# Attention ticks with the maximum first, stores and loads moved, and a new order of the first output sum, in a fused attention + MoE layer

## What was changed

Four things. (1) In VectorE's tick the maximum of block t stands ahead of the normalization of block t-1. (2) The store of a row tile (`xs<-xrow`) gets a token of its own, RW, four half steps ahead of RS; the reads of V in its transposed layout (VL) are issued by GpSimd's queue, not SyncE's. (3) In chunk 0 of the second part, OUT takes the down projection's eight blocks ahead of attention's four (`out_part`). (4) The last chunk's ticks are spread over 44 half steps, not 30, so that they reach into OUT, and the loads and the router behind them are placed 6 to 17 half steps later.

```diff
--- before.py
+++ after.py
@@ -37,6 +37,12 @@
     return ("OUT", c, (r - 16) // 12, (r - 16) % 12)
 
 
+def out_part(c, b):
+
+
+    return (b + 4) % 12 if c == 0 else b
+
+
 def step_block(m):
     k, c, a, b = step_kind(m)
     if k == "V":
@@ -45,7 +51,7 @@
         return 8 + a
     if k == "UP":
         return 24 + a
-    return 40 + 12 * a + b
+    return 40 + 12 * a + out_part(c, b)
 
 
 def first_use(m):
@@ -54,9 +60,7 @@
 
 
 def first_step(m):
-    if m < NA_STEPS:
-        return m % 24
-    return NA_STEPS + (m - NA_STEPS) % 40
+    return min(x for x in range(m + 1) if step_block(x) == step_block(m))
 
 
 def wslot_of(m):
@@ -122,6 +126,8 @@
             put(b, ("LNa", k))
             put(b + 1, ("LNb", k))
             put(b + 2, ("LNc", k))
+            if LNSEQ[k][0] == "R":
+                put(b + 2, ("RW", LNSEQ[k][1]))
             put(b + 3, ("XT", k, 0))
             put(b + 4, ("XT", k, 1))
             if LNSEQ[k][0] == "R":
@@ -135,7 +141,7 @@
         for ts in range(4):
             put(48 * c + 16 + 5 + 2 * ts, ("VL", 4 * c + ts))
         for t in range(19):
-            h = 48 * (c + 1) + 1 + (t if c < 3 else (30 * t) // 19)
+            h = 48 * (c + 1) + 1 + (t if c < 3 else (22 * t) // 9)
             put(h, ("AT", c, t))
 
     for c in range(4):
@@ -143,9 +149,9 @@
         for ts in range(4):
             if c == 0:
                 put(hb - 9 + ts, ("XRL", ts))
-                put(hb + 27 + ts // 2, ("OTL", ts))
-                put(hb + 28 + ts, ("XB", ts))
-                put(hb + 34 + ts, ("XBB", ts))
+                put(hb + 39 + ts // 2, ("OTL", ts))
+                put(hb + 41 + ts // 2, ("XB", ts))
+                put(hb + 51 + ts // 2, ("XBB", ts))
             else:
                 put(hb - 40 + 4 * ts, ("XRL", 4 * c + ts))
                 put(hb + 2 + 2 * ts, ("OTL", 4 * c + ts))
@@ -159,15 +165,15 @@
                          + [x for x in slots[2 * NM - 1] if x[0] == "PS"])
 
     ho = 2 * NA_STEPS + 32
-    put(ho + 1, ("BL",))
-    put(ho + 2, ("RT1",))
-    put(ho + 10, ("RK",))
-    put(ho + 11, ("RT2",))
-    put(ho + 16, ("RS2", 0))
-    put(ho + 20, ("RS2", 1))
-    put(ho + 30, ("RM",))
-    put(ho + 31, ("RT3",))
-    put(ho + 33, ("G", 0), ("G", 1))
+    put(ho + 9, ("BL",))
+    put(ho + 9, ("RT1",))
+    put(ho + 16, ("RK",))
+    put(ho + 17, ("RT2",))
+    put(ho + 24, ("RS2", 0))
+    put(ho + 29, ("RS2", 1))
+    put(ho + 36, ("RM",))
+    put(ho + 37, ("RT3",))
+    put(ho + 39, ("G", 0), ("G", 1))
     put(ho + 46, ("GU", 0))
     put(ho + 50, ("GD", 0))
     put(ho + 52, ("SU", 0, 0), ("SU", 0, 1))
@@ -583,13 +589,15 @@
                 elif kind == "LNc":
                     if 4 <= tok[1] < 30:
                         xl(tok[1] + 2)
-                elif kind == "RS":
+                elif kind == "RW":
                     t = tok[1]
                     k = LNPOS[("R", t)]
                     E.wait_ge(a_xh, k + 1)
                     E.wait_ge(v_xl, k + 1)
                     E.dma_start(out=xs[128 * t:128 * t + 128, :],
                                 in_=xrow[:, 2048 * (k % 2):2048 * (k % 2) + 2048]).then_inc(s_rx[k % 2], 16)
+                elif kind == "RS":
+                    t = tok[1]
                     x_ready(E, "R", t)
                     E.dma_start(out=sxT[t], in_=xrt[:, 2048 * (t % 2):2048 * (t % 2) + 2048]).then_inc(s_sx[t % 2], 16)
                 elif kind == "VS":
@@ -598,17 +606,6 @@
                     E.wait_ge(v_v, u + 1)
                     E.dma_start(out=svt[4 * c + ts][:, 1024 * hf:1024 * hf + 1024],
                                 in_=vst[:, 1024 * ts:1024 * ts + 1024]).then_inc(s_vs[ts], 16)
-                elif kind == "VL":
-                    t = tok[1]
-                    ts = t % 4
-                    E.wait_ge(s_vs[ts], 32 * (t // 4 + 1))
-                    if t >= 4:
-                        E.wait_ge(t_o, 4 * (t - 4) + 4)
-
-                    for j in range(8):
-                        src = bass.AP(svt.tensor, t * 262144 + 2048 * j, [[128, 16], [16384, 16], [1, 128]])
-                        E.dma_start(out=vpv[j:j + 121:8, 2048 * ts:2048 * ts + 2048].rearrange(
-                            "p (v x) -> p v x", v=16), in_=src).then_inc(s_vl[ts], 16)
                 elif kind == "AT":
                     c, t = tok[1], tok[2]
                     if t >= 3 and (t - 3) % 4 == 3:
@@ -700,6 +697,17 @@
                     E.wait_ge(a_sd, n + 1)
                     E.tensor_tensor(rwd[:, 4096 + o:5120 + o], rsd[:, o:o + 1024], rwd[:, o:o + 1024],
                                     ALU.subtract).then_inc(g_sd, 1)
+                elif kind == "VL":
+                    t = tok[1]
+                    ts = t % 4
+                    E.wait_ge(s_vs[ts], 32 * (t // 4 + 1))
+                    if t >= 4:
+                        E.wait_ge(t_o, 4 * (t - 4) + 4)
+
+                    for j in range(8):
+                        src = bass.AP(svt.tensor, t * 262144 + 2048 * j, [[128, 16], [16384, 16], [1, 128]])
+                        E.dma_start(out=vpv[j:j + 121:8, 2048 * ts:2048 * ts + 2048].rearrange(
+                            "p (v x) -> p v x", v=16), in_=src).then_inc(s_vl[ts], 16)
                 elif kind == "G":
                     i = tok[1]
                     E.wait_ge(v_id, 1)
@@ -816,7 +824,8 @@
                 if h == 1:
                     mm.then_inc(t_w, 1)
 
-            def out_half(m, c, hf, ks, h):
+            def out_half(m, c, hf, pos, h):
+                ks = out_part(c, pos)
                 if h == 0:
                     w_ready(m)
                     if ks >= 4 and hf == 0:
@@ -825,6 +834,7 @@
                 for ts in (2 * h, 2 * h + 1):
                     if ks == 0:
                         E.wait_ge(s_ol[ts], 16 * (c + 1))
+                    if pos == 0:
                         if hf:
                             E.wait_ge(v_ev, 8 * c + ts + 1)
                         else:
@@ -837,8 +847,8 @@
                             s_h = hT_v[:, 0, i, 128 * ts:128 * ts + 128]
                             s_l = hT_v[:, 1, i, 128 * ts:128 * ts + 128]
                         mm = triple(ps[ts][:], s_h, s_l, wcol(m, False, 512 * k2, 512), wcol(m, True, 512 * k2, 512),
-                                    ks == 0 and k2 == 0, ks == 11 and k2 == 1)
-                    if ks == 11 and ts < 3:
+                                    pos == 0 and k2 == 0, pos == 11 and k2 == 1)
+                    if pos == 11 and ts < 3:
                         mm.then_inc(t_out, 1)
                 if h == 1:
                     mm.then_inc(t_w, 1)
@@ -1069,6 +1079,10 @@
 
             def tick(c, t):
                 g = 16 * c + t
+                if t < 16:
+                    E.wait_ge(t_s, g + 1)
+                    E.tensor_reduce(ats[:, 12 * (g % 2):12 * (g % 2) + 4], p4[:].rearrange("p (b f) -> p b f", b=4),
+                                    AX.X, ALU.max, negate=True).then_inc(v_mx, 1)
                 if 1 <= t < 17:
 
                     n = g - 1
@@ -1084,10 +1098,6 @@
                         ins = E.scalar_tensor_tensor(phl_v[:, n % 2, 1, b, :], e3[:, b, :], ats[:, s + 8 + b:s + 9 + b],
                                                      phl_v[:, n % 2, 0, b, :], ALU.mult, ALU.subtract)
                     ins.then_inc(v_pl, 1)
-                if t < 16:
-                    E.wait_ge(t_s, g + 1)
-                    E.tensor_reduce(ats[:, 12 * (g % 2):12 * (g % 2) + 4], p4[:].rearrange("p (b f) -> p b f", b=4),
-                                    AX.X, ALU.max, negate=True).then_inc(v_mx, 1)
                 if 3 <= t < 19:
                     n = g - 3
                     tt, b = n // 4, n % 4
```

## The program it belongs to

```python
xn = layernorm(x)
q, k, v = split(xn @ w_qkv.T)                       # 16 heads of 64
o = softmax(q @ k.T * 64**-0.5) @ v
att = o @ w_proj.T + b_proj
# ffn
cw = top-2 weights of sigmoid(xn @ gate.T)          # 8 experts
r = relu(einsum('th,eih->tei', xn, up_weights))     # 512 wide
routed = einsum('tei,ehi,te->th', r * r, down_weights, cw)
sh = relu(xn @ shared_up.T)                         # 2048 wide
out = x + att + routed + (sh * sh) @ shared_down.T
```

## The kernel as it stood

| | us |
|---|---|
| median of 3 runs | 2060.46 |
| profiled execution, its own time | 2055.56 |
| its span on the slowest core | 2054.0 |
| spans of the 8 cores | 2039.6 to 2054.0 |

### Profiler output for the unedited kernel

The page is one execution under the profiler, slowest core; times in us unless marked ns, Lnnn a source line. Parts: engine busy times, 40 slices in busy tenths (PEclk is TensorE's granted clock), DMA queues, the critical chain, the costliest instruction groups (busy, mean ns, idle before and its releaser), DMA issues.

```text
span 2054.0 us, 39691 instructions; the slowest of 8 cores (2039.6 to 2054.0 us)
## 1 busy us (share of the span) xinstructions
PE 1953.6 (95%) x14426; PEld 1076.2 (52%) x14426; DVE 1058.0 (52%) x1650; ACT 858.5 (42%) x1591; POOL 563.6 (27%) x373
## 2 busy tenths in 40 slices
PE   5998899889989979989999999999999999999999
PEld 2444544544545445434566566565565665664444
DVE  4465755675576477571485334336655334344432
ACT  3354533453454355321465444445555544542100
POOL 0000000000000000011266565565565565552210
PEclk9999999999999999999999999999999999999999
DMA  6984476247427743776634353546635354337895
GB/s 194 260 261 134 130 204 207 88 130 224 146 87 219 240 133 122 229 252 240 236 104 169 110 206 119 184 140 199 220 96 185 124 185 124 104 107 271 267 312 202
DMA packets 139710, 367.75 MB, mean 179 GB/s; under 512 B 54392, under 2 KB 54648, under 8 KB 137464
## 3 DMA queue, kind: packets, MB, share of 16 engines
q1 hardware_dynamic: 108848, 260.83, 39.9%
q0 software_dynamic: 30672, 104.38, 15.2%
HBM read 392.91 MB, written 102.24 MB: 241 GB/s over the span
## 4 chain that ended last, share of the span: by engine, by line
PE 71%; DVE 12%; ACT 7%; issue 5%; DMA 3%; SPq 2%; DVEq 0%; ACTq 0%
PE p L754 23%; PE p L755 23%; PE p L756 23%; ACT e_sb L1415 4%; PE p L857 3%; DVE phl L1084 2%; DVE phl L1081 2%; DVE ats L1089 2%; SPq L610 1%; DMA bias_sb<-biasb 1%; DMA xs<-xrow 1%; ACT wb L1337 1%; DMA wb<-sblk 1%; DVE xrow L1030 1%; DVE vst L1038 1%
## 5 line engine op out<-in xcount | busy, mean ns | idle before, releaser
L701 POOL TENSOR_TENSOR rwd<-rsd,rwd 128x1024 bf16<-128x1024 f32 x156 | 342.4, 2222 | 153.6 <-ACT rwd L1474 153.5
L696 POOL DMA_DIRECT2D sblk<-wb x64 | 34.3, 536 | 916.0 <-DVE wb L1257 916.0
L756 PE MATMUL p<-xgT,rwu 128*128 128x128 bf16 x1248 | 211.0, 219 | 0.0
L754 PE MATMUL p<-xgT,rwu 128*128 128x128 bf16 x1248 | 211.0, 219 | 0.0
L755 PE MATMUL p<-xgT,rwu 128*128 128x128 bf16 x1248 | 211.0, 219 | 0.0
L754 PE MATMUL p<-wb,hT 128*128 128x512 bf16 x512 | 195.3, 381 | 7.1 <-DVE wb L1257 5.5
L754 PE MATMUL p<-xrT,wb 128*128 128x512 bf16 x512 | 195.9, 383 | 0.0
L754 PE MATMUL p<-xaT,wb 128*128 128x512 bf16 x512 | 195.8, 382 | 0.0
L755 PE MATMUL p<-xrT,wb 128*128 128x512 bf16 x512 | 195.6, 382 | 0.0
L756 PE MATMUL p<-xrT,wb 128*128 128x512 bf16 x512 | 195.4, 382 | 0.0
L755 PE MATMUL p<-xaT,wb 128*128 128x512 bf16 x512 | 195.4, 382 | 0.0
(11 more groups left out here) (190 smaller groups left out, 3991.0 us busy)
## 6 DMA issues: line engine op xcount, KB each, us to landing
wb<-sblk SPq DMA_DIRECT2D x192, 512.0 KB, 5.0
wsf<-wblk SPq DMA_DIRECT2D x64, 512.0 KB, 6.4
sblk<-wb POOLq DMA_DIRECT2D x64, 512.0 KB, 6.9
ysc<-yst SPq DMA_DIRECT2D x39, 512.0 KB, 2.8
svt<-vst SPq DMA_DIRECT2D x32, 256.0 KB, 6.3
vpv<-svt SPq DMA_DIRECT2D x128, 64.0 KB, 4.2
xa<-x_res SPq DMA_DIRECT2D x16, 512.0 KB, 4.9
xs<-xrow SPq DMA_DIRECT2D x16, 512.0 KB, 6.6
```

Of the source, the lines that this page charges most:

```text
L701: E.tensor_tensor(rwd[:, 4096 + o:5120 + o], rsd[:, o:o + 1024], rwd[:, o:o + 1024], ALU.subtract).then_inc(g_sd, 1)
L754: E.matmul(dst, a_h, b_h, start=first, stop=False)
L756: return E.matmul(dst, a_l, b_h, start=False, stop=stop)
```

## Measured

Change in run time: -2.3%.

| | before | after |
|---|---|---|
| median, us | 2058.88 | 2009.52 |
| profiled execution, us | 2055.56 | 2009.19 |
| its span on the slowest core, us | 2054.0 | 2007.7 |
| spans of the 8 cores, us | 2039.6 to 2054.0 | 2000.1 to 2007.7 |
| mean granted clock of the 8 cores | 0.988 to 0.994 | 0.998 to 1.000 |

The ratio is 0.9767, with a 95% interval of 0.9748 to 0.9786: about 48 us faster.

A forecast was written before the change was run, and what follows sets the result against it. The prediction took TensorE to bound the kernel, busy 1953.6 of 2054.0 us. From 2060.5 us it took 39 off and put 15 on, giving 2036, then 2038 us with new waits in OUT; range 2015 to 2060 us.

The forecast's parts named there:

- 22 in UP: UP of chunk 0: spreading the last ticks over 44 half steps takes back 16 us of waits and 6 us of clock.
- 8.5 in OUT: OUT: moving the bias's use and the router apart wins 5.5 us of TensorE's wait and 3 us of clock.
- the row stores: Row tiles: the earlier store frees xrow, worth 4.4 us and about as much once more in the next chunk.
- the maximum first: VectorE's tick: the new order costs 0.3 us more in some 45 ticks of three chunks, about 13 us.
- the router ahead of the last ticks: Last chunk's ticks: the router placed ahead of the last two may stall TensorE by 2 us.
- new waits in OUT: OUT: some of the gain is lost to new waits, taking the sum of 2036 us to 2038 us.
- V's loads: DMA queues: moving V's loads to GpSimd's idle queue was counted as nothing.
- That the change can win only ahead of 1000 us: Whole kernel: only idle time and lowered clock ahead of 1000 us can be won back, about 100 us in all.
- Spacing, order and router: UP and OUT: spread ticks win 16 and 6 us, bias and router apart 5.5 and 3 us, less 2 us stall.
- Steady ticks: VectorE's steady ticks: the loop goes from 4.64 us to 4.95 us with the maximum ahead of the normalization.
- the clock's share: Steady ticks: any effect of lowered clock was left out of the loss of about 13 us, so no size was given.
- The clock: UP and OUT: lowered clock won back, 6 us with the spread ticks and 3 us with bias and router apart.

## Afterwards

### Why the prediction was wrong: the maximum's place was counted as a loss of 13 us and is a gain of about 8

The kernel went from about 2058 to 2009.5 us; the forecast was 2038 us. It took 39 us off (22 in UP, 8.5 in OUT, 8.8 for the row stores), put 15 us on (13 for the maximum first, 2 for the router ahead of the last ticks), and allowed about 2 us for new waits in OUT.

The main cause of the measured gain is the wider spacing of the last chunk's ticks, in the stage UP of the second part's chunk 0, where VectorE and ScalarE, not TensorE, set the pace of these ticks. The runs cut the gain, 46 us from the 2055.7 us that the kernel before took beside them, into three steps: wider spacing with OUT's new order and the later router 24.8 us (2055.7 to 2031.0), the row stores and V's loads 14.0 us (to 2017.0), the maximum first 7.5 us (to 2009.5). With the order and the later router but the old spacing the kernel took 2050.5 and 2052.1 us, UP stayed at 139.0 us, and OUT gave 7.9 us on the slowest core and 3.4 us on the mean of the eight; so about 20 of the 24.8 us are the spacing. UP itself fell from 138.1 to 102.4 us on the slowest core, but 8.0 us of that are matmuls of 6 ticks that now run in OUT.

Counted another way, on the mean of the 8 cores, TensorE's waits behind 60 us fell from 69.9 to 44.7 us and the time lost to a lowered clock from 17.1 us to nothing.

Point by point:

- That the change can win only ahead of 1000 us: right. The work behind the first OUT took 1072.8 us before and 1074.6 us after.
- Spacing, order and router, counted at 28.5 us with the router's stall taken off: right in mechanism and near in size, 24.8 us. The stall of 5.5 us behind the router and the bias went, and UP fell to 106.6 us with these parts alone, close to the 102.4 us of the whole change, in which TensorE has no idle time there. The 2 us that the router ahead of the last ticks was to cost did not come: from 700 to 1000 us TensorE's only waits in the changed kernel are 1.1 us for pts and 0.6 us for xb. The 8.5 us for OUT were read from the slowest core, where the stall was longest; the mean core had 3.4 us to give.
- The row stores, counted at 8.8 us, and V's loads, counted as nothing: too small. The two QK stages fell by 13.1 us. With the earlier store alone the kernel was 11 us faster, with V's loads on GpSimd's queue alone about 10 us; both together gave 14.0 us, measured as the difference of two runs that have both or neither. In the two QK stages it is 10.0, 9.6 and 11.0 us on the mean of the cores. So for the most part they remove the same wait twice: ScalarE may not write `xrow` before the store has landed, and the store stood late in SyncE's list and also behind 5.4 us of V's loads in its queue. One step that failed is "V's loads on GpSimd's idle queue I count as nothing": an idle receiver was looked at, not the queue that was relieved. Alone it would have been worth 10 us; on top of the earlier store it is worth 1 to 3 us. The Trainium skill (DMA: Bandwidth & Descriptors, "Issuing engines are not separate DMA queues") says that issuing from several engines saves only the sequencer's time to initiate them, usually small beside the DMA itself. The traces agree in that the loads themselves did not get faster (4.2 us to landing before, 6.6 us after), but here the saved time, 5.1 to 7.1 us for the eight loads of one tile, is itself on the path.
- The maximum first, counted as a loss of 13 us: this is the step that failed most, by 21 of the 28.5 us that were missed. With the maximum first alone the kernel took 2037.6 us for 2055.7; with it put back in the changed kernel, 2017.0 for 2009.5 us. So it gives 18 us alone, and about 8 us on top of the rest. Three things were wrong in it.
  - Steady ticks do get longer, from 4.64 to 5.22 us, more than the 4.95 us of the forecast. But before, four ticks in each V stage took 6.3 us, because VectorE waited 1.57 us in each for ScalarE's cast of V, which stands behind the exponentials; they take 5.2 to 5.3 us now. The three V stages went from 225.6 to 226.9 us: no loss to speak of. The forecast multiplied the steady tick by 45 and left out the ticks that were not steady.
  - In UP the forecast gave the order no effect. There, the exponential that waits for a late maximum stands in ScalarE's queue ahead of UP's ReLU, and VectorE waits for that ReLU before it comes to the next maximum: a ring of 7.93 us (0.60 + 1.62 + 0.71 + 2.80 + 2.20), against 6.05 us with the maximum first. That is why the order alone took 16.4 us out of UP. Once ticks are spread it adds less (4.2 us in UP, 4.0 us in OUT on the slowest cores): ticks two half steps apart need 6.87 us and meet the ring, those three apart have 9.46 us and room for it.
  - The forecast left "the clock's share" out of this term, and on top of the rest that share is all of it. With the maximum last in the changed kernel TensorE waits 44.1 us behind 60 us on the mean of the cores, with the maximum first 44.7 us: UP and OUT wait 5.4 us less (1.7 for 7.1 us) and the V stages of chunks 1 to 3 5.1 us more (31.1 for 26.0 us). But with it last 8.3 us are lost to lowered clock, with it first none. The maximum first turns TensorE's waits of 1.56 to 1.67 us into more and shorter ones, none over 1.2 us for pts.
- The clock, counted at 9 us: too small. TensorE's waits fell by 28.4 us, the span by 46.3 us; the other 18 us are lowered clock that is gone, as the granted clock of 0.94 to 0.98 in five of the stages before is 1.00 in every stage behind 60 us after. It is a share of the terms above, not one beside them. On the kernel before, TensorE's timeline shows one such place, behind a wait of 1.67 us for pts that follows another of 1.65 us six microseconds earlier:

```profile
245.08 0.25 PE L754 MATMUL p<-pts,vpv 128*64 128x128 bf16 x2 [1.67 <-DVE pts L1102]
...
248.13 0.63 PE L755 MATMUL p<-xaT,wb 128*128 128x512 bf16 x1
248.56 0.63 PE L756 MATMUL p<-xaT,wb 128*128 128x512 bf16 x1
...
250.36 0.38 PE L756 MATMUL p<-xaT,wb 128*128 128x512 bf16 x1
250.57 0.38 PE L754 MATMUL p<-xaT,wb 128*128 128x512 bf16 x1
```

  Matmuls start 0.43 us apart, then 0.21 us again: the lower and the upper of the two levels, 1.2 and 2.4 GHz. Such a pair of waits does not always bring it: on this core a like pair, 1.56 and 1.67 us, stands at 198 and 205 us, and three times more later, with the clock at full. In the kernel after, the same place has waits of 1.01 and 0.87 us and no slow matmul:

```profile
244.54 0.25 PE L762 MATMUL p<-pts,vpv 128*64 128x128 bf16 x2 [1.01 <-DVE pts L1112]
...
246.13 0.38 PE L762 MATMUL p<-xaT,wb 128*128 128x512 bf16 x1
246.78 0.38 PE L762 MATMUL p<-xaT,wb 128*128 128x512 bf16 x1
```

  The Trainium skill (TensorE: Matmul & The Clock Gate, "What's actually happening") tells of a gate in front of the array with these two levels, set by how busy the array has been; the traces agree with the levels, by the 0.43 and 0.21 us.

What stays open: OUT's new order and the later router were tested together, so which of the two took OUT's stall away is not shown. That the shorter waits are what keeps the clock up is read from the runs with and without them, of which the order of VectorE's tick is the only difference; why some waits of 1.6 us are followed by lowered clock and others are not stays open.

### What to carry to other kernels

Where two engines feed each other in order, write down the whole ring of one round, with what stands between in both queues, before a reordering is priced; an instruction that releases another engine belongs early, even if the loop in the steady case gets longer by it. Price the rounds that meet other work, not only the steady one, and look at how long the single waits become, not only at their sum. When an issue is moved to an idle queue, ask what stood behind it in the old one.

### What the runs showed of the hardware that was not expected

Two kernels with the same sum of TensorE's waits differed by some 8 us, through the clock. The changed kernel and the one with the maximum put back behind the normalization both let TensorE wait about 44 us behind 60 us (44.7 and 44.1 us, mean of the cores). Between 60 and 1900 us the changed kernel has no wait of 1.5 us or more on any core and not one stretch of lowered clock; the other has 10 to 12 such waits on a core, most of 1.56 to 1.67 us, and lost 6.8 to 10.2 us to half clock. Not each of these waits brought it: on the slowest core the clock fell within 2.2 us behind six of its ten and stayed at full for longer behind the other four. And the eight loads of one V tile took SyncE's queue for 5.1 to 7.1 us, 0.6 to 0.9 us for one, where most of its other DMAs took 0.3 to 0.5 us; on GpSimd they took 0.57 us each, so that queue is not much quicker, but the row store no longer stands behind them.
